# Attention's output bias as one row in TensorE's sum, the feed-forward bias loaded between weights, LayerNorm rows and up weights last, new instruction lists

**Trace summary.** One profiled execution on the slowest core, in us unless ns is written; L12 is line 12 of the kernel. 1 busy time (PEld: TensorE's weight loads), 2 busy tenths in 40 slices (PEclk: granted clock), 3 DMA queues, 4 the chain that ended last, 5 costly groups with the idle time before them and its releaser, 6 DMA issues.

```text
span 113.2 us, 3048 instructions; the slowest of 8 cores (112.5 to 113.2 us)
## 1 busy us (share of the span) xinstructions
PE 103.3 (91%) x1116; PEld 71.9 (64%) x1116; DVE 79.2 (70%) x252; ACT 63.0 (56%) x171; POOL 48.7 (43%) x131
## 2 busy tenths in 40 slices
PE   6999999979998899999999999898899999899770
PEld 4788888748855569548875544555656556369540
DVE  2234189769879939924476869999789889777760
ACT  4013314843671491180472888899989987747610
POOL 6650004761348888263026538820013527537300
PEclk9999999999999999999999999999999999999997
DMA  2989789999999997103542640000000000000013
GB/s 70 285 241 278 187 223 260 267 381 411 307 316 339 336 350 298 41 0 104 140 138 69 181 120 6 3 0 0 6 0 0 6 0 0 0 0 6 3 52 134
DMA packets 6780, 15.73 MB, mean 139 GB/s; under 512 B 927, under 2 KB 5102, under 8 KB 5742
## 3 DMA queue, kind: packets, MB, share of 16 engines
q1 hardware_dynamic: 6622, 15.53, 44.6%
q10 hardware_dynamic: 144, 0.00, 0.1%
HBM read 12.91 MB, written 0.52 MB: 119 GB/s over the span
## 4 chain that ended last, share of the span: by engine, by line
PE 53%; DVE 30%; issue 5%; POOL 4%; ACT 3%; DVEq 0%; POOLq 0%
DVE mx L1342 6%; PE bank_B L396 4%; PE bank_A L581 3%; PE bank_A L560 3%; PE bank_B L560 3%; PE bank_A L500 3%; PE bank_B L581 3%; PE bank_A L404 2%; PE bank_A L402 2%; PE bank_B L506 2%; PE bank_A L684 2%; PE bank_A L386 2%; PE bank_B L491 2%; DVE arena L1330 2%; PE bank_B L692 2%
## 5 line engine op out<-in xcount | busy, mean ns | idle before, releaser
L404 PE MATMUL bank_A<-idle 128*128 128x256 bf16 x53 | 9.7, 273 | 0.0
L386 PE MATMUL bank_A<-ident,arena 128*128 128x128 f32 x32 | 6.6, 290 | 0.6 <-DVE arena L1111 0.5
L402 PE MATMUL bank_A<-idle 128*128 128x256 f32 x22 | 6.5, 391 | 0.0
L404 PEld LDWEIGHTS bank_A<-idle 128*128 128x128 bf16 x53 | 4.9, 98 | 1.8 <-issue 0.4
L1049 POOL TENSOR_TENSOR arena<-arena 128x256 f16<-128x256 f32 x4 | 2.7, 672 | 7.8 <-ACT arena L836 7.8
L396 PE MATMUL bank_B<-idle 128*128 128x256 bf16 x24 | 5.1, 406 | 1.0 <-DVE idle L1101 1.0
L1342 DVE TENSOR_REDUCE mx<-bank_B 128x4 f32<-128x512 f32 x8 | 5.5, 684 | 0.7 <-PE bank_B L645 0.7
L1342 DVE TENSOR_REDUCE mx<-bank_A 128x4 f32<-128x512 f32 x8 | 5.4, 682 | 0.6 <-PE bank_A L645 0.6
L386 PEld LDWEIGHTS bank_A<-ident,arena 128*128 128x128 f32 x32 | 3.4, 141 | 3.7 <-DVE arena L1111 1.5
L874 ACT ACTIVATE arena<-bank_B,factor 128x512 f32<-128x512 f32 x8 | 5.3, 692 | 0.2 <-PE bank_B L673 0.2
L874 ACT ACTIVATE arena<-bank_A,factor 128x512 f32<-128x512 f32 x8 | 5.4, 688 | 0.0
(11 more groups left out here) (263 smaller groups left out, 341.0 us busy)
## 6 DMA issues: line engine op xcount, KB each, us to landing
w<-in_w SPq DMA_DIRECT2D x8, 1024.0 KB, 18.4
chosen<-wvo_in SPq DMA_DIRECT2D x8, 128.0 KB, 2.5
chosen<-staged SPq DMA_DIRECT2D x8, 128.0 KB, 2.3
tern_in<-in_tern SPq DMA_DIRECT2D x1, 768.0 KB, 7.8
b<-in_b SPq DMA_DIRECT2D x5, 128.0 KB, 7.0
wqk<-in_wqk SPq DMA_DIRECT2D x1, 512.0 KB, 3.7
x<-in_x SPq DMA_DIRECT2D x4, 128.0 KB, 7.5
wvo_in<-in_wvo SPq DMA_DIRECT2D x1, 512.0 KB, 6.4
```

What stands on the lines that cost most here:

```text
L386: mm = pe.transpose(bank[:, c * P:(c + 1) * P], t[:, c * P:(c + 1) * P], w.ident[:])
L402: pe.matmul(bank[:, 0:D], zeros, zeros.unsqueeze(1).to_broadcast([P, DC, P]), start=True, stop=True)
L404: pe.matmul(bank[:, 0:D], w.idle[:, 0:P], w.idle[:], start=True, stop=True)
```

**Old kernel.**

- median of 3 runs: 115.49 us (115.03 to 115.5)
- profiled execution, its own time: 115.01 us
- its span on the slowest core: 113.2 us
- spans of the 8 cores: 112.5 to 113.2 us
- granted TensorE clock, 8 cores: 0.99 to 0.995
- busy: TensorE, VectorE, ScalarE, GpSimd: 91%, 70%, 56%, 43%
- chain that ended last: TensorE, VectorE, issue: 53%, 30%, 5%
- moved by DMA, over the span: 15.73 MB

**Computes.**

```python
x = x + xattn0(ctx, ctx, layernorm(x), Wk, Wv, bv, Wq, bq, Wo, bo)   # one head; ends in "@ Wo.T + bo"
x = x + ffn0(layernorm(x), Wc, bc, W1, b1, W2, b2)
x = x + xattn1(layernorm(x), ctx, wq, wk, wv, wo, ln_gamma, ln_beta)  # 16 heads, 8 of keys; rounded weights
x = x + ffn1(layernorm(x), W, Wp, bp, sim, temp, Wd0..Wd3, Wu0..Wu3)

def ffn0(x, Wc, bc, W1, b1, W2, b2):          # groups of 32 tokens, 32 experts in 4 sets
    logits = einsum('bntd,des->bntes', grouped, Wc) + bc + tie
    perm = (logits == max over the 32 tokens of logits)
    permuted = einsum('bntd,bntes->bnesd', grouped, perm)
    inner = relu(einsum('bnesd,esdf->bnesf', permuted, W1) + b1)
    result = einsum('bnesf,esdf->bnesd', inner, W2) + b2
    return einsum('bnesd,bntes->bntd', result, perm)

def xattn1(...):
    out = (out - mu) * rsqrt(var + LN_EPS) * ln_gamma + ln_beta
    return bit_linear(out, wo)

def ffn1(...):
    scale = exp(min(temp, CLAMP_MAX))
    proj = l2norm(x @ Wp.T + bp); simn = l2norm(sim, axis=0)
    lw = softmax(proj @ simn * scale)
    return x @ W.T + (lw of the best of 4) * ((x @ Wd.T) @ Wu.T of that one)
```

**Modification.**

- `bo` and `temp` are loaded as one row of 257 numbers on one partition. TensorE multiplies it by a row of ones into A[3], and the product of bv and Wo is added to it there; VectorE copies all 257 columns out. Before, both came from `rows`, loaded onto all 128 partitions, and VectorE added `bo` to the product.
- `rows` (gamma, beta, bp) and `wu` are the last loads; those who use them wait for them at o_gamma and up.
- The four loads of `b1` stand apart: one ahead of ctx.2, two behind the first load of w1, one behind the last. `wc` comes ahead of w1, and all of w1 ahead of w2. `wc`, `wd` and `b2` share a semaphore.
- The lists of all five engines are new, with fewer products of zeros in TensorE's.

```diff
-ROWS = {"bo0": D, "gamma": D, "beta": D, "bp": PROJ, "temp": 1}
+ROWS = {"bo0": D, "temp": 1, "gamma": D, "beta": D, "bp": PROJ}
...
 SP_ORDER = """
-    wqk x.0 x.1 wvo ctx.0 ctx.1 tern router.0 ctx.2 rows ctx.3 x.2 x.3 b2 wd wu b1.0 b1.1 b1.2 b1.3 wc w2.0 w1.0 w1.1 w1.2 w1.3 w2.1 w2.2 w2.3
+    wqk ctx.0 x.0 x.1 wvo bo ctx.1 tern router.0 x.2 x.3 b1.0 ctx.2 ctx.3 b2 wd wc w1.0 b1.1 b1.2 w1.1 w1.2 w1.3 b1.3 w2.0 w2.1 w2.2 w2.3 rows wu
 """
...
 PE_ORDER = """
-    keep.0.3 fold_qk keep.0.11 ctx_T.0 keep.1.6 x_T.0 ctx_T.1 keep.3.5 x_T.1 queries.0 queries.1 fold_vo fold_bias keep.0.2 tern_total scores.0
-    scores.1 values.0 keep.1.7 probs_T.0 values.1 probs_T.1 router_fold keep.3.3 ctx_T.2 ctx_T.3 attended.0 x_T.2 keep.0.3 x_T.3 queries.2 queries.3
-    attended.1 scores.2 scores.3 values.2 probs_T.2 keep.0.3 probs_T.3 values.3 attended.2 attended.3 x1_T.0 x1_T.1 logits.0 logits.1 centre b2_order
-    choice_T.0 choice_T.1 x1_T.2 keep.3.7 x1_T.3 keep.4.2 gather.0 gather.1 logits.2 logits.3 hidden.0.0 hidden.0.1 choice_T.2 choice_T.3 hidden_T.0.0
-    hidden_T.0.1 gather.2 keep.0.1 gather.3 results.0.0 results.0.1 hidden.1.0 results.0.2 results.0.3 hidden.1.1 c_T.0 hidden_T.1.0 c_T.1 c_kv.0
-    hidden_T.1.1 c_kv.1 results.1.0 results.1.1 scatter.0 results.1.2 results.1.3 c_kT.0 scatter.1 c_T.2 c_kT.1 rounded_T.0 c_T.3 keep.2.2 q_project.0
-    c_kv.2 c_kv.3 scatter.2 scatter.3 rounded_T.1 keep.0.3 q_project.1 q_T.0 keep.1.5 scores0.0 c_kT.2 rounded_T.2 q_T.1 keep.3.2 scores1.0
-    q_project.2 c_kT.3 scores0.1 rounded_T.3 keep.2.3 q_project.3 max_T.0 keep.0.3 scores1.1 weights0.0 q_T.2 q_T.3 scores0.2 max_T.1 weights1.0
-    weights0.1 scores1.2 scores0.3 weighted.0 keep.4.1 weights1.1 max_T.2 keep.2.1 scores1.3 weights0.2 heads_T.0 weighted.1 max_T.3 weights1.2
-    heads_T.1 weights0.3 keep.0.2 weighted.2 keep.0.1 weights1.3 heads_T.2 keep.0.5 weighted.3 keep.0.5 heads_T.3 keep.0.8 o_rounded_T.0 o_rounded_T.1
-    keep.2.3 o_rounded_T.2 o_project.0 o_project.1 o_project.2 x3_T.0 x3_T.1 base.0 o_rounded_T.3 keep.1.3 o_project.3 joint.0 x3_T.2 x3_T.3 joint.1
-    joint.2 joint.3 base.1 base.3 base.2 down_T.0 down_T.1 up.0 down_T.2 down_T.3 up.1 up.2 up.3
+    fold_qk ctx_T.0 keep.1.5 x_T.0 ctx_T.1 fold_vo x_T.1 queries.0 queries.1 fold_bias values.0 scores.0 scores.1 tern_total keep.1.4 probs_T.0
+    probs_T.1 values.1 attended.0 attended.1 router_fold keep.0.4 ctx_T.2 ctx_T.3 keep.0.4 x_T.2 x_T.3 x1_T.0 centre queries.2 keep.1.1 queries.3
+    x1_T.1 scores.2 scores.3 logits.0 logits.1 probs_T.2 b2_order values.2 choice_T.0 probs_T.3 values.3 choice_T.1 gather.0 gather.1 attended.2
+    attended.3 hidden.0.0 hidden.0.1 x1_T.2 x1_T.3 hidden_T.0.0 logits.2 logits.3 keep.0.1 choice_T.2 hidden_T.0.1 results.0.0 choice_T.3 gather.2
+    gather.3 results.0.1 results.0.2 results.0.3 hidden.1.0 hidden.1.1 c_T.0 c_T.1 hidden_T.1.0 hidden_T.1.1 c_kv.0 c_kv.1 scatter.0 results.1.0
+    results.1.1 scatter.1 results.1.2 results.1.3 c_kT.0 c_kT.1 keep.0.1 c_T.2 c_T.3 rounded_T.0 keep.1.2 rounded_T.1 keep.2.2 q_project.0 q_project.1
+    c_kv.2 c_kv.3 scatter.2 scatter.3 q_T.0 keep.1.2 q_T.1 scores0.0 c_kT.2 c_kT.3 keep.2.7 scores1.0 scores0.1 keep.2.2 rounded_T.2 keep.3.2
+    rounded_T.3 q_project.2 keep.2.2 q_project.3 max_T.0 keep.0.6 scores1.1 weights0.0 q_T.2 q_T.3 scores0.2 max_T.1 weights1.0 weights0.1 scores1.2
+    scores0.3 weighted.0 weights1.1 max_T.2 keep.2.2 scores1.3 weights0.2 heads_T.0 weighted.1 max_T.3 weights1.2 keep.0.1 weights0.3 heads_T.1
+    weighted.2 keep.0.1 weights1.3 heads_T.2 keep.0.4 weighted.3 keep.0.5 heads_T.3 keep.0.8 o_rounded_T.0 keep.1.6 o_project.0 o_rounded_T.1 keep.2.3
+    x3_T.0 o_project.1 o_rounded_T.2 joint.0 o_rounded_T.3 x3_T.1 o_project.2 o_project.3 joint.1 x3_T.2 x3_T.3 base.0 joint.2 joint.3 base.1 base.3
+    base.2 down_T.0 down_T.1 up.0 down_T.2 up.1 down_T.3 up.2 up.3
 """
...
 ACT_ORDER = """
-    fold_qk ctx_T.0 ctx_T.1 x_T.0 x_T.1 fold_vo router_in softmax.0 softmax.1 tern_scale values.0 probs_T.0 ctx_T.2 ctx_T.3 probs_T.1 x_T.2 x_T.3
-    values.1 c_squares.0 softmax.2 softmax.3 probs_T.2 probs_T.3 values.2 values.3 c_squares.1 x1_T.0 x1_T.1 x1_T.2 x1_T.3 b2_order gather.0
...
+    fold_qk ctx_T.0 ctx_T.1 x_T.0 x_T.1 fold_vo values.0 softmax.0 softmax.1 probs_T.0 probs_T.1 router_in values.1 ctx_T.2 ctx_T.3 c_squares.0
+    x_T.2 tern_scale x_T.3 c_squares.1 x1_T.0 x1_T.1 softmax.2 softmax.3 values.2 b2_order values.3 probs_T.2 probs_T.3 gather.0 gather.1
...
 POOL_ORDER = """
-    ones x_var.0 x_var.1 router_norm x_bias.0 x_bias.1 x_var.2 x_var.3 x_bias.2 x_bias.3 x1_var.0 x1_var.1 x1_var.2 x1_var.3 x1_T.0 x1_T.1 x1_T.2
...
+    ones minus x_var.0 x_var.1 x_bias.0 router_norm x_var.2 x_var.3 x1_var.0 x_bias.1 x1_var.1 c_power.0 x1_T.0 c_power.1 x_bias.2 x_bias.3 x1_T.1
+    x1_var.2 x1_var.3 c_s3.0 choice_T.0 x1_T.2 x1_T.3 c_s3.1 choice_T.1 c_power.2 c_power.3 choice_T.2 c_split.0 c_s3.2 c_split.1 x2_var.0 x2_var.1
...
 DVE_ORDER = """
-    order x_stats.1 x_stats.0 x_aggr.0 x_norm.0 x_aggr.1 x_norm.1 c_squares.0 c_squares.1 queries.0 queries.1 bias_rows tern_sum router_in fold_bias
-    tern_mean scores.0 scores.1 x_stats.2 x_aggr.2 router_sim x_stats.3 router_cols x_aggr.3 probs_T.0 x_norm.2 x_norm.3 c_squares.2 tern_round1
-    wc_order c_s2.0 x1.0 x1_stats.0 probs_T.1 queries.2 queries.3 scores.2 tern_round2 x1_aggr.0 scores.3 x1.1 x1_stats.1 tern_round0 x1_aggr.1
-    probs_T.2 probs_T.3 x1_norm.0 x1.2 x1_norm.1 x1_stats.2 x1_aggr.2 x1.3 x1_stats.3 x1_aggr.3 logits.0 logits.1 greatest.0 greatest.1 x1_norm.2
-    choice.0 choice.1 centre x1_norm.3 spread.0 spread.1 logits.2 greatest.2 tern_clip0 tern_clip1 c_s3.0 choice.2 tern_clip2 hidden.0.0 logits.3
-    greatest.3 choice.3 hidden.0.1 spread.2 hidden_T.0.0 spread.3 c_s2.1 c_squares.3 c_s3.1 results.0.1 hidden_T.0.1 results.0.3 c_s2.2 hidden.1.0
-    hidden.1.1 hidden_T.1.0 hidden_T.1.1 results.1.1 c_s3.2 c_s2.3 c_s3.3 x2.0 x2_stats.0 x2_aggr.0 x2_norm.0 x2_largest.0 s2.0 results.1.3 s3.0
...
-    o_norm.0 o_squares.0 o_gamma.1 o_norm.1 heads.2 o.2 o_stats.2 o_aggr.2 o_squares.1 o_s2.0.2 o_gamma.2 o_norm.2 o_squares.2 heads.3 o_s3.0.2 o.3
-    o_stats.3 o_s2.2 o_aggr.3 o_s3.2 o_gamma.3 o_norm.3 x3.0 x3.1 o_squares.3 o_s2.3 o_s3.3 x3.2 x3_stats.0 x3_stats.1 x3_aggr.0 x3_aggr.1
-    x3_stats.2 x3.3 x3_stats.3 x3_aggr.2 x3_aggr.3 router.0 router.1 router.2 router.3 r_max.0.2 r_less.0.2 r_key.0.2 r_max.2.2 r_less.2.2 r_key.2.2
-    r_first.0.2 r_first.2.2 r_choice.0.2 r_share.0.2 r_down.0 r_down.1 r_choice.2.2 r_share.2.2 r_down.2 r_down.3 output.0 output.1 output.2
-    output.3
+    x_stats.1 order x_stats.0 x_aggr.0 x_aggr.1 x_norm.0 bias_rows x_norm.1 c_squares.0 c_squares.1 queries.0 queries.1 c_s2.0 tern_sum fold_bias
+    router_in scores.0 scores.1 tern_mean x_stats.2 x_aggr.2 x_stats.3 probs_T.0 x_aggr.3 router_sim x1.0 x1_stats.0 x1_aggr.0 router_cols probs_T.1
+    wc_order x_norm.2 x_norm.3 x1_norm.0 x1.1 x1_stats.1 x1_aggr.1 c_squares.2 centre queries.2 x1_norm.1 queries.3 scores.2 scores.3 tern_round0
+    c_s2.1 logits.0 logits.1 greatest.0 choice.0 greatest.1 choice.1 c_s2.2 spread.0 spread.1 tern_round1 probs_T.2 x1.2 x1_stats.2 x1_aggr.2
+    probs_T.3 c_s3.0 x1.3 x1_stats.3 x1_aggr.3 tern_round2 x1_norm.2 c_s3.1 c_squares.3 x1_norm.3 hidden.0.0 hidden.0.1 hidden_T.0.0 logits.2
+    greatest.2 choice.2 logits.3 spread.2 greatest.3 choice.3 spread.3 tern_clip0 tern_clip1 hidden_T.0.1 results.0.1 results.0.3 c_s3.2 c_s2.3
+    tern_clip2 hidden.1.0 hidden.1.1 c_s3.3 hidden_T.1.0 x2.0 x2_stats.0 x2_aggr.0 x2_norm.0 hidden_T.1.1 results.1.1 x2.1 x2_largest.0 x2_stats.1
...
+    o_stats.1 o_aggr.1 o_gamma.1 o_norm.1 o_squares.0 o_squares.1 o_s2.0.2 heads.2 o.2 o_stats.2 o_aggr.2 o_gamma.2 heads.3 o.3 o_s3.0.2 o_stats.3
+    o_aggr.3 o_norm.2 o_gamma.3 o_squares.2 o_norm.3 x3.0 o_s2.2 o_s3.2 o_squares.3 o_s2.3 o_s3.3 x3_stats.0 x3.1 x3_aggr.0 x3_stats.1 x3_aggr.1
+    x3.2 x3.3 x3_stats.2 x3_stats.3 x3_aggr.2 x3_aggr.3 router.0 router.1 router.2 router.3 r_max.0.2 r_less.0.2 r_max.2.2 r_key.0.2 r_first.0.2
+    r_choice.0.2 r_less.2.2 r_key.2.2 r_first.2.2 r_share.0.2 r_down.0 r_down.1 r_share.2.2 r_choice.2.2 r_down.2 r_down.3 output.0 output.1
+    output.2 output.3
 """
...

...
-ROW, COL, RT = offsets(ROWS), offsets(COLS), offsets(ROUTER)
+ROW, COL, RT = offsets({n: k for n, k in ROWS.items() if n not in ("bo0", "temp")}), offsets(COLS), offsets(ROUTER)

...
-        w.cols, w.rows = sb("cols", [P, sum(COLS.values())]), sb("rows", [P, sum(ROWS.values())])
+        w.cols, w.rows = sb("cols", [P, sum(COLS.values())]), sb("rows", [P, sum(ROWS.values()) - D - 1])
...
-        w.m, w.bqk, w.wvo, w.bo = sb("m", [P, DC, D]), sb("bqk", [P, DC]), sb("wvo", [P, DC, D]), sb("bo", [P, D])
+        w.m, w.bqk, w.wvo, w.bo = sb("m", [P, DC, D]), sb("bqk", [P, DC]), sb("wvo", [P, DC, D]), sb("bo", [P, D + 1])
...
         def together(at, n):
...
+        w.bo_row = place(3072, [D + 1])[2][0:1]
...
     def rows(_):
```

(77 more changed lines are left out.)

**Outcome.** Slower: a run takes 0.56% more time than it did.

The changed kernel took 116.63 us (median of 20 runs, lowest 115.52), the kernel before 115.56 us (20 runs). The ratio is 1.0056, interval [1.0029, 1.0083]: slower by 0.6 us, where 3 us less were forecast. Runs in which a whole die ran at a lower clock, or whose time stood well above the fastest of their kernel, are left out of the ratio; the 13 that are left of the changed kernel have a median of 116.11 us, and later runs are set beside that number.

A forecast was written before the change was run, and what follows sets the result against it. The path was taken to run through TensorE and VectorE for most of the span. Fillers -3.9 us, bias product +0.4, 0.5 given back: -3.0 us, so 112.5 us, range 110.2 to 115.2.

The forecast's parts named there:

- theory A: TensorE between logits.2's two products: its next instruction block arrives late by a 16 KB packet, stopping it 1.5 to 2.1 us.
- Removing 33 fillers is worth 3.9 us, if what stands in their place is ready.: TensorE before the first rounded_T: fillers cut from 53 to 20, worth 3.9 us, replacements thought mostly ready; 0.5 us given back.
- The added bias product: TensorE's bias row: one more product, half of fold_bias's 0.86 us, so 0.4 us added.
- Pair 0 can start its hidden products several microseconds earlier.: hidden.0.0, at 42.09 us before, starts several us earlier as VectorE takes pair 0 through residual, choice and spread first.
- The loads come near the path, but neither the end of w1 and b1 nor the last w2 should hold by much.: Loads: w1 and b1 end by 31 us, last w2 near 44; hidden products at 35 to 38, little holding.
- From the x2 stage on, the work is the same and nothing is taken off.: Stages from x2 to the outputs: same work, so nothing is taken off the forecast saving there.
- The strongest way to the other side: missing fillers turn into waits, and the clock falls.: TensorE: waits on ctx, w2 or pair 1's choice chain, clock below 0.99, pair 1 later; 116.8 us; chance of slower 0.11.

**Why the prediction was wrong.**

**The cause.** The changed kernel is slower because TensorE stops near 40 us, behind its 699th recorded instruction: for 1.5 to 2.1 us inside the product of logits for unit 2, on every core. That it has run out of instructions there is theory A, which foretold where the stop would go; the traces show the stop and the packet ahead of it, not what TensorE lacked. On six of the eight cores the granted clock then falls, to 0.67 to 0.80 in a stretch of 5 us. From the first hidden product of pair 0 to that of pair 1 these six take 1.3 to 2 us more than the two whose clock held; up to 0.6 us of it is a longer stop, so the fall costs 1.0 to 1.5 us there. With the same stages in the same order, but 36 fewer instructions in TensorE's start, so that the 699th lies in a stage that TensorE comes to later, neither happened: 113.97 us instead of 116.11, ratio 0.9858 [0.9813, 0.9903] to the kernel before instead of 1.0056. With 38 instructions more in the start it moved to a place 38 instructions earlier in the work. In every trace that has such a stop it stands behind the 699th recorded instruction of TensorE or 256 later, whatever product comes next (logits.2 in the changed kernel, hidden.0.1 with 38 instructions more, hidden.1.0 behind the 955th).

**Why the change brought it about.** The packet that ran last ahead of the stop can be set against the moment when TensorE passed the 443rd recorded instruction, 256 ahead of the 699th. Between the two places the kernel before took 7.06 us, and the packet ran 0.5 to 1.4 us after the first of them. In the changed kernel the 256 instructions took 4.57 us, as they are nearly all of the hidden products of pair 0 (64 f32 products, 256 instructions in 3.6 us), which the new order brings together at 35.65 us, and the packet ran 3.8 to 4.4 us after the first place, at 39.2 to 41.7 us. TensorE went on 2.2 to 2.8 us after it, which together is more than 4.57 us. In the kernel with 36 fewer instructions the packet was as late (3.3 to 4.2 us), but the 256 instructions lasted 6.5 to 6.7 us. With the last w2 loads held back the packet ran 0.7 to 1.0 us after the first place on seven of eight cores and the product of logits ran through there, though late weights then cost more. So the loads delayed the packet in these kernels; but the DMA engines were as full before (0.98 to 1.02) as after, and why the packet waited so little there is not shown.

**"Removing 33 fillers is worth 3.9 us, if what stands in their place is ready."** This is the step that failed. It weighed fillers by time alone and took data and semaphores for all that "ready" means; what was not ready was, by theory A, the instructions. Measured are 1.5 to 2.1 us of stop on every core, and the fall of the clock to 0.67 to 0.80 behind it on six. With the stop gone, the time was 1.6 us below the kernel before (ratio 0.9858) instead of 0.6 above it, so the step cost some 2.2 us; 3 us less were forecast. The median of the slowest spans fell by 2.3 us (113.8 to 111.5); the rest lies outside the spans, where these runs have 2.2 to 3.1 us and the kernel before 1.8 to 1.9. The added bias product, put at 0.4 us, took 0.6 (14.66 to 15.29 us).

**"Pair 0 can start its hidden products several microseconds earlier."** Right: 35.3 instead of 42.06 us on core 7. Part of these 6.8 us is work that now comes after these products, the x1 transposes and logits of pair 1; at the second hidden product of pair 1, ahead of which both kernels have done the same work, the kernel without the stop leads by 4.4 us. It was this success that brought the 256 instructions ahead of the stop down to 4.57 us, from 7.06 between the same counts before.

**"The loads come near the path, but neither the end of w1 and b1 nor the last w2 should hold by much."** Right for the data: the hidden products of pair 0 ran without a wait in the trace of core 2. It was wrong to stop there, as the loads also held back the packet: it ran 3.8 to 4.4 us after the 443rd instruction with them queued, and 0.7 to 1.0 us after it on seven cores with the last of them held back. (The values of `rows` were first read at 87.2 us before, not near 94; nothing hangs on it.)

**"From the x2 stage on, the work is the same and nothing is taken off."** Mis-sized. On core 3 of the kernel without the stop, hidden.1.1 starts at 50.37 us, 4.4 us ahead of the kernel before (54.79), the first x3 at 94.87, 2.9 us ahead (97.80), and the last output at 107.35, 2.7 us ahead (110.04). Of the lead of 4.4 us, 0.7 is gone by the first maximum (68.90 against 72.64), 0.6 in the maxima (the last at 82.25 against 85.38), 0.2 up to x3, and 0.2 up to the last output. In the changed kernel the clock also fell in the outputs: on its slowest core the last starts 3.05 us after the first, against 2.2 us on a core whose clock had held near 45 us. Putting the old ends of the lists back into the changed kernel won nothing (1.0054 [1.0010, 1.0098]), so these pieces are read from traces and not tested singly.

**"The strongest way to the other side: missing fillers turn into waits, and the clock falls."** It came out this way, with the clock falling after a wait as named, but at 116.6 and with another wait than ctx, w2 or the choice chain (the last of these was 0.53 us). Over 13 runs of the changed kernel, the 22 core records with a clock of 0.99 or more have a mean span of 111.2 us, the 28 below 0.97 one of 113.3 us: the clock is what parts the cores. Its chance, 0.11, was low; whether the 33 fillers fewer had a part in the fall is not shown. In the eight traces the clock falls between 40 and 55 us only behind a stop of 1.5 us or more (changed kernel and old ends), or, with the loads held back, behind waits for weights of 2.6 to 3.8 us. A stop alone does not bring it: the clock stayed at 1.00 on two cores of the changed kernel with stops of 1.5 and 1.6 us, and on all cores in one execution with 38 instructions more and in one with 7 more fillers behind the stop, with stops of up to 1.9 and 2.1 us. Those two took 114.13 and 114.11 us.

What stays open: whether the clock would hold across the stop with more fillers behind it (with 8 in place of 1 it held in the profiled execution, and the median stayed at 116.41 us); why the packet waited 0.5 to 1.4 us in the kernel before and 3.8 to 4.4 us in the changed one under equally full DMA engines; and what makes the 0.3 us and more by which the times grew beyond the spans.

**What to carry to other kernels.**

Count instructions as well as time where a reordering brings small products together while loads are queued. Here 256 recorded instructions passed in 4.57 us, the packet of the "instruction" queue ran 3.8 to 4.4 us after the first of them, and TensorE went on 2.2 to 2.8 us after the packet, with a stop of 1.5 to 2.1 us in between; where the 256 lasted 6.5 to 6.7 us, a packet 3.3 to 4.2 us after their first brought no stop at their end. A stop marked "issue" in the same place on all cores, between two instructions with no wait between them, is to be compared with that queue's packets. In this kernel 36 instructions fewer or 38 more far ahead of the stop moved it, which was the test, and 36 fewer were a cheap cure (ratio 0.9858), as the 699th then fell in slower work; in the kernel before the same edit brought a stop of 0.18 to 1.30 us about on six cores. Count such places by the records of a trace: here f32 products left two of each kind, f32 transposes one. And look at the cores one by one: in the changed kernel the clock fell on six of eight, whose spans were 111.5 to 113.4 us, and the slowest of them sets the time; core 7, with a stop of 1.5 us and the clock kept near it, took 110.7 us (core 3, with 1.6 us and the clock kept too, 112.9, but its hidden.0.0 had begun 1.7 us later than core 2's).
